# A residual sum moved from VectorE (out of PSUM) to GpSimd (out of SBUF)

**Profile.** How to read it: one execution, slowest core, us unless ns; L and a number is a source line. 1 busy time by engine, 2 the same in 40 slices (tenths; PEclk the granted TensorE clock), 3 DMA queues, 4 the chain that set the end, 5 groups by cost and what they waited for, 6 DMA issues and landing times.

```text
span 1339.6 us, 25035 instructions
## 1 busy us (share of the span) xinstructions
PE 1192.8 (89%) x7974; PEld 740.3 (55%) x7974; DVE 939.5 (70%) x1940; ACT 806.5 (60%) x1367; POOL 144.2 (11%) x148
## 2 busy tenths in 40 slices
PE   5664999999999888898998589999999998999896
PEld 5663555555555565666665445555555555665554
DVE  5889766666766388778877666666666746767775
ACT  2334666666666666566654166666666656767762
POOL 5001000000000023333333400000000000000000
PEclk8887999999999899999999689999999998999998
DMA  9755444444443324535544364444444400233212
GB/s 164 156 118 201 125 122 122 121 116 120 122 123 85 49 71 107 141 121 142 145 97 97 111 227 123 123 122 123 120 117 119 122 14 1 97 150 140 97 49 97
DMA packets 157414, 154.71 MB, mean 115 GB/s; under 512 B 99408, under 2 KB 149200, under 8 KB 153376
## 3 DMA queue, kind: packets, MB, share of 16 engines
q1 hardware_dynamic: 156272, 153.44, 42.0%
q10 hardware_dynamic: 1072, 0.35, 0.2%
HBM read 127.55 MB, written 26.21 MB: 115 GB/s over the span
## 4 chain that ended last, share of the span: by engine, by line
PE 56%; DVE 18%; issue 18%; ACT 3%; POOL 3%; DMA 2%; DVEq 0%; SPq 0%; POOLq 0%; ACTq 0%
PE ps L653 36%; PE ps L636 5%; PE ps L639 5%; DVE xball L1334 2%; PE ps L708 2%; PE ps L734 2%; DVE zs L1136 2%; DVE zs L1240 2%; DVE xball L1388 2%; PE ps L799 2%; DMA xball<-x 2%; DVE sg L1106 2%; POOL rstd L572 2%; DVE var L1228 2%; DVE xball L1254 1%
## 5 line engine op out<-in xcount | busy, mean ns | idle before, releaser
L653 PE MATMUL ps<-xs,tabs 128*128 128x432 f16 (+3 forms) x1344 | 249.7, 341 | 0.5 <-DVE xs L1185 0.5
L653 PE MATMUL ps<-xs,mb 128*128 128x432 f16 (+3 forms) x1344 | 249.0, 341 | 0.0
L938 ACT ACTIVATE zs<-ps 127x448 f32 (+1 forms) x128 | 122.1, 954 | 192.8 <-PE ps L653 192.7
L653 PEld LDWEIGHTS ps<-xs,tabs 128*128 128x128 f16 x1344 | 131.5, 98 | 111.5 <-issue 2.1
L653 PEld LDWEIGHTS ps<-xs,mb 128*128 128x128 f16 x1344 | 131.5, 98 | 109.9
L1183 DVE CAST xs<-xs 128x448 f16<-128x448 f32 x128 | 50.4, 394 | 173.0 <-ACT xs L918 173.0
L1167 DVE TENSOR_TENSOR xs<-zs,xs 128x448 f16<-128x448 f16 (+1 forms) x128 | 120.4, 941 | 19.4 <-DVE xs L1164 12.0
L931 ACT ACTIVATE xs<-xs 63x864 f16<-63x864 f16 x128 | 116.6, 911 | 19.8 <-POOL xs L547 10.7
L799 PE MATMUL ps<-xball,ftb 128*128 128x448 f32 x224 | 109.2, 611 | 15.8 <-DVE ftb L1325 9.4
L932 ACT ACTIVATE xs<-xs 63x864 f16<-63x864 f16 x128 | 117.8, 920 | 1.5
L1186 DVE TENSOR_REDUCE xsum<-xs 128x448 f32 (+1 forms) x128 | 116.5, 910 | 0.0
(11 more groups left out here) (154 smaller groups left out, 1704.0 us busy)
## 6 DMA issues: line engine op xcount, KB each, us to landing
xball<-x SPq DMA_DIRECT2D x20, 1568.0 KB, 9.5
tabs<-tabm_dram SPq DMA_DIRECT2D x64, 448.0 KB, 3.5
mb<-tabm_dram SPq DMA_DIRECT2D x64, 448.0 KB, 3.5
y<-xball SPq DMA_DIRECT2D x15, 1568.0 KB, 5.3
xs<-x SPq DMA_DIRECT2D x8, 896.0 KB, 6.3
xs<-x SPq DMA_DIRECT2D x8, 672.0 KB, 5.3
xs<-x SPq DMA_DIRECT2D x3, 1568.0 KB, 11.2
tabs<-tab_dram SPq DMA_DIRECT2D x64, 63.0 KB
```

What stands on the lines that cost most here:

```text
L653: mm = nc.tensor.matmul(bank[:, cols(lo, hi)], tm[j][:, a, o:o + P], x2h[:, j % 2, b, cols(lo + d, hi + d)], start=(n_ == 0), stop=(n_ == ...
L938: nc.scalar.activation(channel(c)[0:VALID, :], ps[0:VALID, 2 + j % 2, 0:COLS], ACT.Copy).then_inc(conv_kept, 1)
```

**Old kernel.**

- median of three runs: 1341.67 us (1340.81 to 1342.32)
- the profiled execution: 1341.44 us
- its span in the trace: 1339.6 us
- granted TensorE clock, mean: 0.947 of full speed
- busy: TensorE, VectorE, ScalarE, GpSimd: 89%, 70%, 60%, 11%

**Reference program.**

```python
# block 1
x1 = layernorm over channels of x (with gain and bias)
x2 = silu(dw3x3(x1))
s  = dw5x5(x2) + dilated dw7x7(x2) + dw1x9(x2) + dw7x1(x2)
g  = sigmoid(mean(x2) @ w_gate.T)
s  = s * g                                   # gate, one number per image and channel
m  = einsum('oc,bchw->bohw', w_mix, s)
m  = groupnorm(m, 8 groups, eps 1e-5) * gn_g + gn_b
x  = x + 0.1 * (s + alpha * silu(m))         # u = x + 0.1 * s is the skip sum
# block 2: attention over channels
q, k, v = standardised 1x1 projection of x, q and k l2-normalised over pixels
x  = x + proj(softmax(q k^T * temperature) v)
```

**Patch.** ScalarE scales the gated copy by 0.1 x gate instead of by the gate. GpSimd adds that copy to x, SBUF to SBUF; the sum on VectorE is gone. The mix output is a tenth as large, so the group norm's epsilon is scaled by 0.01. TensorE no longer waits for the sum before it refills a bank; ScalarE waits for it before it overwrites an `sg` buffer. GpSimd runs sums and roots in one fixed order.

```diff
-EPS_GN = 1e-5
+S_SCALE = 0.1
+EPS_GN = 1e-5 * S_SCALE * S_SCALE
 # GpSimd
-                group_root(h * PAIRS)
...
+                def skip(i, g):
+                    n = h * PAIRS + i
+                    if g == 0:
+                        pool.wait_ge(x_in[i % YBUF], x_uses(h, i))
+                    pool.wait_ge(sg_ready, n * GROUPS + g + 1)
+                    u = xb[i % YBUF][:, g * PIX:(g + 1) * PIX]
+                    nc.gpsimd.tensor_tensor(out=u, in0=u, in1=sg[:, (i * GROUPS + g) % 2, :], op=ALU.add).then_inc(u_done, 1)
+
+                for i in range(PAIRS + 1):
+                    front, back = i < PAIRS, i > 0
+                    ahead = back and h + 1 < HALVES
+                    for g in range(GROUPS):
+                        if front:
+                            skip(i, g)
+                        if back and g == 1:
+                            norm_root(h * PAIRS + i)
+                        if ahead and g in (3, 5):
+                            one_root(i - 1, g // 2 - 1)
+                    if ahead:
                         one_root(i - 1, 2)
...
+                    if front:
+                        group_root(h * PAIRS + i)
+                    if ahead:
                         for slot in range(3, GROUPS):
                             one_root(i - 1, slot)
...
 # TensorE, transposes(g)
                             pe.wait_ge(sg_ready, m - 1)
-                            pe.wait_ge(u_done, m - 1)
 # TensorE, final(0)
                                 pe.wait_ge(sg_ready, (n + 1) * GROUPS)
-                                pe.wait_ge(u_done, (n + 1) * GROUPS)
 # ScalarE, gated(g)
                             act.wait_ge(mix_ready, m - 1)
+                            act.wait_ge(u_done, m - 1)
...
-                                             scale=gate_of(0, i)).then_inc(sg_ready, 1)
+                                             scale=gate_of(1, i)).then_inc(sg_ready, 1)
 # VectorE
-                for row, factor in ((1, 0.05), (0, 0.5)):
-                    v.tensor_scalar(gate[:, row, :], gate[:, 0, :], 1.0, factor, ALU.add, ALU.mult).then_inc(gate_scaled, 1)
-                dve.wait_ge(gate_scaled, 2 * (h + 1))
+                v.tensor_scalar(gate[:, 1, :], gate[:, 0, :], 1.0, 0.5 * S_SCALE, ALU.add, ALU.mult).then_inc(gate_scaled, 1)
...
-                    def skip(g):
-                        j = kk * GROUPS + g
...
-                        v.scalar_tensor_tensor(out=u, in0=src, scalar=gate_of(1, i), in1=u,
-                                               op0=ALU.mult, op1=ALU.add).then_inc(u_done, 1)
...
-                        if front:
-                            skip(g)
-                            if g in SQ_SLOT:
-                                mix_square(SQ_SLOT[g])
+                        if front and g in SQ_SLOT:
+                            mix_square(SQ_SLOT[g])
```

More of the change, by code:

```diff
@@ L579, in _ @@
                     nc.gpsimd.memset(xw[0].rearrange("p (y w) -> p y w", w=PITCH)[:, :, W:], 0.0).then_inc(pads_ready, 1)
-                group_root(h * PAIRS)
[L581 to L585, removed]
+                def skip(i, g):
[16 more added lines that the diff above has]
+                    if ahead:
                         one_root(i - 1, 2)
-                        if i < PAIRS:
-                            group_root(h * PAIRS + i)
+                    if front:
+                        group_root(h * PAIRS + i)
+                    if ahead:
                         for slot in range(3, GROUPS):
                             one_root(i - 1, slot)
[L591 to L595, removed]
         @block.tensor
@@ L802, in step @@
                     if front:
-                        pe.wait_ge(gate_scaled, 2 * (h + 1))
+                        pe.wait_ge(gate_scaled, h + 1)
                         pe.wait_ge(conv_kept, (h + 1) * C)
@@ L966, in _ @@
                                      scale=0.5 / N).then_inc(gate_ready, 1)
-                act.wait_ge(gate_scaled, 2 * (h + 1))
+                act.wait_ge(gate_scaled, h + 1)
                 mix_banks, fin_banks = MIX_BANKS[h], FIN_BANKS[h]
```

**Predicted.** In the steps TensorE was taken as close to full, its largest single wait being for VectorE's softmax weights. Gains of 6.3 us (first half) and 4.4 us (second), together about 10.5 us, gave 1331 us, range 1322 to 1341 us.

**Effect.** Slower: a run takes 1.8% more time than it did.

The changed kernel takes 1363.32 us, the median of four runs (1362.92 to 1371.86), against 1341.54 us before: a ratio of 1.0177, with a 95% interval of 1.0137 to 1.0218 that one run at 1371.86 us widens. It is slower by some 22 us.

What follows compares the result with a forecast made beforehand.

Steps and rivals of the forecast that it cites:

- VectorE's relief, 10.5 us: Steps: 112 skip sums leaving VectorE shorten TensorE's softmax wait, 6.3 us gained in first half, 4.4 us in second.
- The sum on GpSimd, 1.05 us: Front loop: each added sum of 448 elements estimated at 1.05 us, from GpSimd's nearest operation, 1.15 to 1.21 us for 512.
- ScalarE hardly waits for it: Front loop: GpSimd's sums and roots take about 11.5 us of some 15 us, two buffers deep, so ScalarE hardly waits.
- What is added is only GpSimd's time and ScalarE's wait: Steps: the only cost counted was GpSimd's sums and roots, about 11.5 us per front loop, and ScalarE hardly waiting.
- The strongest way to the other side: Sum of 1.6 us or more, or behind a waiting root, delays ScalarE's gated copy: about 1348 us; slower had chance 0.11.

**Why the prediction was wrong.**

The forecast was 1331 us, faster; the kernel took 1363.32 us.

**The main cause.** While GpSimd runs a sum that reads SBUF, those of VectorE's attention instructions that read two tensors from SBUF, or copy or scale one SBUF tensor into another, do not finish. Four of them grew from 7.9 to 26.5 us in the second half's steps, in the chain that leads to the softmax. With 56 such sums over idle data added to the kernel before, for which nobody waits, the kernel took 1365.66 us, 24 us more than without them; with the changed kernel's sums cut to 8 of 448 columns, and every wait kept, it took 1322.65 us. The Trainium skill states this in "SBUF — State Buffer", section "Who interferes with whom": VectorE and GpSimd share one pair of ports, and a VectorE instruction with two SBUF inputs, or in a two-port mode, is blocked for the whole of a GpSimd instruction that got there first. The trace agrees: the copy between two SBUF tiles took 1.15 instead of 0.22 us, and the line with one input in PSUM kept its 0.35 us.

**The larger part of the time came through TensorE's clock.** TensorE waited longer for the softmax, 17.1 instead of 10.7 us in all, and its mean granted clock in these steps went from 0.94 to 0.89 of full speed, between its levels of 1.2 and 2.4 GHz. In one step it had been busy 12.1 of 16 us in the front loop (the seven groups of pixels) and was then granted 0.89 in the rest; before, it had been busy 11.7 of 14 us there and was granted 1.00:

```profile
1209.00:1225.00 16.00, 12.05 (x85) 7.42 (x81) 9.43 (x29) 10.92 (x31) 8.47 (x8) 0.99 0.28 102
1225.00:1240.00 15.00, 14.84 (x147) 9.70 (x148) 10.01 (x22) 8.77 (x15) 0.56 (x1) 0.89 0.26 108
```

```profile
1204.00:1218.00 14.00, 11.67 (x83) 7.26 (x79) 10.54 (x36) 10.65 (x30) 0.70 (x1) 1.00 0.32 117
1218.00:1232.00 14.00, 13.84 (x156) 9.30 (x156) 10.05 (x23) 8.79 (x16) 0.56 (x1) 1.00 0.28 116
```

(The first pair is the changed kernel, the second the kernel before: span of the window, TensorE's busy time first, and the granted clock as the third number from the end.) The steps differ: of the seven with a front loop and a rest, the rest was granted 0.80 to 0.89 in six of the changed kernel, and 0.88 or 0.89 in two of the kernel before; the others had 1.00. With two matmuls on constants put into the wait for the softmax in seven of the second half's steps, the changed kernel took 1347.19 us, 16 us less, though VectorE's stalls stayed; the kernel before gained nothing by them (1340.36 us). The Trainium skill's "TensorE: Matmul & The Clock Gate", section "What's actually happening", calls the throttled state the default that activity releases. The changed kernel agrees with it: with the matmuls added its granted clock in these steps was 0.96 instead of 0.89.

Point by point:

- *VectorE's relief, 10.5 us.* Right in direction, too small: with the sums cut to 8 columns the kernel gained 19 us. By the traces about 12 us of it lay in the first half, as the second half's convolutions then began at 762.13 instead of 774.54 us, against a forecast of 6.3 us; some 8 us lay in the second half's steps (241 instead of 249 us), against 4.4 us. The forecast held the first half's gain to be at most TensorE's wait of 8.4 us for the softmax, and that was no bound: with the short sums TensorE's steps of the first half were 12 us shorter, of which 10 us (277.4 to 267.3 us) is busy time for the same matmuls at a granted clock of 0.96 instead of 0.93, and only 2 us is idle time.
- *The sum on GpSimd, 1.05 us.* It took 1.14 us.
- *ScalarE hardly waits for it.* Right: 4.3 us in ten waits in the first half's steps and 1.7 us in six in the second's.
- *What is added is only GpSimd's time and ScalarE's wait.* This is the step that failed. The forecast kept VectorE's other durations at the values of a trace in which GpSimd was busy for 11% of the span and had none of its long operations near the attention steps of the second half. In their place the runs showed four attention instructions 18.6 us longer in the second half's steps, and TensorE 11.3 us longer idle and 13.7 us longer busy behind them.
- *The strongest way to the other side.* Slower was foreseen only by a sum of 1.6 us or more, or one held up behind a root, that makes ScalarE's gated copy wait for its buffer, at 1348 us. That mechanism did not show; the loss was 15 us larger and came another way.

In the first half there are stalls too (the copy takes 1.04 us on average, and the two `pn` lines ahead of it 0.83 and 0.90 instead of 0.35 and 0.29 us), but the two lines of the softmax kept their length there, TensorE's wait for the softmax fell from 8.4 to 6.6 us, and the clock was not lost: over the steps TensorE was idle 7 us longer than before and busy 9 us less for the same matmuls, at 0.97 instead of 0.93. So 2.6 us was gained there, of the 12 us that short sums give. Why the longer idle time lowered the clock in one half and not in the other was not tried; the two halves differ in how the waits lie. With only the second half's sums put back on VectorE the kernel took 1341.11 us, the time of before.

What stays open is how much of the loss would come back if the stalls alone were shortened, with the full sums still on GpSimd. Holding GpSimd until the one copy was done, which brought that copy back to 0.23 us, gave 1361.66 us, not clear of the changed kernel.

**What to carry to other kernels.**

Before work goes from VectorE to GpSimd, list the VectorE instructions that will run beside it and read two tensors from SBUF, or copy or scale from SBUF to SBUF: here each was held until the GpSimd instruction beside it ended, so many small ones on a dependent chain are the worst neighbours of a long one. Durations of before do not hold for an engine whose neighbour was idle in that trace; a dummy operation that nobody waits for, put where the new one would run, shows this in one run. And a longer wait of TensorE costs twice where the granted clock falls behind it, so count its busy time for the same matmuls beside its idle time.

**What was not expected of the hardware.**

- GpSimd's root releases VectorE's copy, and GpSimd's next sum starts at once: the root ended at 1215.03 us, the sum shows from 1214.99 us and the copy from 1215.06 us. The one waiting for GpSimd thus lost to it nearly every time, 1.15 us at the median of 16.
- Two matmuls whose result nobody reads, 1.7 us in each of seven steps that had waited some 2.1 us for the softmax, made the changed kernel 16 us faster.
